# Layer norm sums moved to VectorE, squares one strip ahead, own row sums ahead of the strip's sum, in a four-layer graph network

**Trace summary.** How to read it: one execution, slowest core, us unless ns; L and a number is a source line. 1 busy time by engine, 2 the same in 40 slices (tenths; PEclk the granted TensorE clock), 3 DMA queues, 4 the chain that set the end, 5 groups by cost and what they waited for, 6 DMA issues and landing times.

```text
span 3185.8 us, 37316 instructions
## 1 busy us (share of the span) xinstructions
PE 3151.6 (99%) x16354; PEld 1071.6 (34%) x16354; DVE 1016.1 (32%) x1576; ACT 1117.2 (35%) x895; POOL 28.3 (1%) x68
## 2 busy tenths in 40 slices
PE   7999999999999999999999999999999999999999
PEld 2333333333333333333333333333333333333333
DVE  2732488875487755221110000000000131110103
ACT  6100000000000005556586665576655433333330
POOL 0000000000000000000000000000000000000000
PEclk9999999999999999999999999999999999999999
DMA  9999999889787899888899988899888999999999
GB/s 406 421 368 421 393 400 419 357 348 382 282 348 329 332 341 393 333 328 330 303 386 347 352 331 307 308 398 354 331 330 301 357 398 417 405 408 400 404 408 400
DMA packets 160291, 1160.84 MB, mean 364 GB/s; under 512 B 17792, under 2 KB 18304, under 8 KB 19072
## 3 DMA queue, kind: packets, MB, share of 16 engines
q1 hardware_dynamic: 158544, 1153.77, 91.5%
q10 hardware_dynamic: 1584, 4.69, 0.4%
HBM read 1156.28 MB, written 2.10 MB: 364 GB/s over the span
## 4 chain that ended last, share of the span: by engine, by line
PE 95%; DMA 3%; ACT 2%; DVE 1%; issue 0%; ACTq 0%; DVEq 0%
PE shared_ps L666 70%; PE sum_ps L713 14%; PE shared_ps L713 7%; DMA slots<-adj_units 2%; PE shared_ps L692 2%; PE sum_ps L692 1%; ACT vecs L509 1%; PE post_ps L793 1%; ACT partial L509 0%; DMA resid<-x_rows 0%; PE post_ps L761 0%; PE post_ps L833 0%; ACT slots L607 0%; DVE small L863 0%; DVE small L864 0%
## 5 line engine op out<-in xcount | busy, mean ns | idle before, releaser
L666 PE MATMUL shared_ps<-slots,vecs 128*64 128x512 f32 x10256 | 2221.0, 593 | 2.0 <-DMA slots<-adj_units 1.3
L607 ACT ACTIVATE slots<-slots 128x2048 f32<-128x2048 f32 x541 | 1027.2, 1908 | 880.1 <-PE shared_ps L666 548.5
L666 PEld LDWEIGHTS shared_ps<-slots,vecs 128*64 128x64 f32 x10256 | 733.6, 137 | 1446.1 <-issue 1436.4
L1033 DVE TENSOR_TENSOR slots<-slots 128x2048 f32<-128x2048 f32 x235 | 538.4, 2291 | 29.5 <-DMA slots<-adj_units 7.8
L713 PE MATMUL sum_ps<-slots,vecs 128*64 128x512 f32 x2000 | 441.6, 593 | 0.0
L1011 DVE TENSOR_TENSOR sum_sb<-shared_ps,partial 128x512 f32<-128x512 f32 x35 | 24.2, 692 | 1027.8 <-PE shared_ps L666 1027.8
L713 PE MATMUL shared_ps<-slots,vecs 128*64 128x512 f32 x1432 | 318.7, 595 | 9.0 <-DMA slots<-adj_units 8.5
L713 PEld LDWEIGHTS sum_ps<-slots,vecs 128*64 128x64 f32 x2000 | 142.7, 137 | 279.0 <-issue 276.3
L1002 DVE TENSOR_TENSOR partial<-sum_ps,partial 128x512 f32<-128x512 f32 x59 | 40.8, 691 | 596.1 <-PE sum_ps L713 447.5
L577 ACT ACTIVATE vecs<-partial 128x256 f32<-128x256 f32 x16 | 5.8, 409 | 507.8 <-DVE partial L961 507.8
L713 PEld LDWEIGHTS shared_ps<-slots,vecs 128*64 128x64 f32 x1432 | 100.5, 137 | 213.0 <-issue 184.6
(11 more groups left out here) (92 smaller groups left out, 615.1 us busy)
## 6 DMA issues: line engine op xcount, KB each, us to landing
slots<-adj_units SPq DMA_DIRECT2D x1080, 1024.0 KB, 8.2
partial<-adj_units SPq DMA_DIRECT2D x17, 1024.0 KB, 10.1
vecs<-adj_units SPq DMA_DIRECT2D x3, 1024.0 KB, 28.0
resid<-x_rows ACTq DMA_DIRECT2D x1, 1536.0 KB, 10.2
out_rows<-resid ACTq DMA_DIRECT2D x1, 1280.0 KB, 4.6
out_rows<-resid ACTq DMA_DIRECT2D x3, 256.0 KB, 4.8
weights<-w_pairs ACTq DMA_DIRECT2D x1, 384.0 KB, 8.3
resid<-x_rows ACTq DMA_DIRECT2D x1, 256.0 KB, 4.3
```

Source lines behind the costliest of these rows:

```text
L607: nc.scalar.activation(slot, slot, ACT.Square).then_inc(squared, 1)
L666: last = nc.tensor.matmul(to[i * D:(i + 1) * D, g, :], vecs[:, (k - 1 + g) % 2, col * NT + 2 * q + b, :], slot[:, b, i * BANK:(i + 1) * BA ...
L1033: nc.vector.tensor_tensor(row_sums[:, :, :], first, slot, ALU.add).then_inc(rows_added, 1)
```

**Starting point.**

- median of 3 runs: 3189.28 us (3188.02 to 3189.98)
- the profiled execution: 3187.64 us, span 3185.8 us
- PE (TensorE) busy: 3151.6 us, 99% of the span
- DVE (VectorE) busy: 1016.1 us, 32%
- ACT (ScalarE) busy: 1117.2 us, 35%
- DMA, read from HBM: 1156.28 MB, 364 GB/s over the span
- VectorE's row additions, L1033: 235, mean 2291 ns
- VectorE's sum over features of one strip, 128x512 (L879): 685 ns
- TensorE, one "alone", "own" or "diag" block of four units: 6.87 us
- TensorE, one "shared" or "column" block: 13.73 us

**Task.**

```python
h = relu(layernorm(x)); x = x + L0(h, adj)   # twice: h = tanh(concat([adj @ h, h]) @ W[k])
h = relu(layernorm(x)); x = x + 1.0 - 0.1 * h - 0.01 * sum(h * (adj @ h), axis=1)
h = relu(layernorm(x)); x = x + L2(h)        # three times, w = adj * adj: h = (w @ h) @ W.T + b
h = relu(layernorm(x)); x = x + L3(h)        # a = adj + I, deg = a.sum(1), d = deg ** -0.5
                                             # L3 = (d[:, None] * a * d[None, :]) @ h @ W
```

**Change tried.** Three things. The sum over the features of a strip comes from one VectorE reduction in `mean` instead of eight ScalarE copies with an accumulator. ScalarE's squares of strip n + 1 are issued ahead of the Relu of strip n, and VectorE's mean of n + 1 ahead of the root of n. In the first sweep the additions of an own block for the row sums are made as its units come, ahead of `take_first_sum`, and the fold follows right after it, except in the last strip, where the fold stays in `end_post`.

```diff
--- before.py
+++ after.py
@@ -353,7 +353,6 @@
         dtmp = scratch[:, 2, 0:4 * NTILES].rearrange("p (c t) -> p c t", t=NTILES)
         x_sum, x_dev, neg_mean, x_scale = (dtmp[:, c, :] for c in range(4))
         x_shift = dinv
-        unused = partial[:, 1, 0:LATE_STRIP, :].rearrange("p s (t d) -> p (s t) d", d=D)
         unused_2 = vecs[:, 1, 0:LATE_STRIP * NT, :]
         weights = sb("weights", [P, SWEEPS + 1, P])
         bias_sb = sb("bias_sb", [P, 3, D])
@@ -509,11 +508,6 @@
                     last = nc.scalar.activation(to(t), resid[:, t, :], func, **col)
                 last.then_inc(done_sem, 1)
 
-            def add_up(n):
-                if n < 3:
-                    act.wait_ge(x_loaded[n], 16)
-                by_tile(n, ACT.Copy, x_summed, lambda t: unused[:, t % (LATE_STRIP * NT), :], accum_out=x_sum)
-
             def copy_turned(k, s):
                 to = partial[:, 0, s, :] if k == 1 else turned_sb
                 act.wait_ge(turned, turns_before(k, s) + 1)
@@ -526,12 +520,15 @@
                 nc.scalar.activation(partial[:, 0, s, :], post_ps, ACT.Copy).then_inc(
                     begun_copied, 1)
 
-            add_up(1)
+            def square(n):
+                act.wait_ge(mean_ready, n)
+                by_tile(n, ACT.Square, x_squared, lambda t: unused_2[:, t % (LATE_STRIP * NT), :],
+                        bias=neg_mean, accum_out=x_dev)
+
+            square(1)
             for n in range(1, T):
                 if n + 1 < T:
-                    add_up(n + 1)
-                act.wait_ge(mean_ready, n)
-                by_tile(n, ACT.Square, x_squared, lambda t: unused_2[:, t % (LATE_STRIP * NT), :], bias=neg_mean, accum_out=x_dev)
+                    square(n + 1)
                 act.wait_ge(scale_ready, n)
                 by_tile(n, ACT.Relu, vec_ready, lambda t: vecs[:, 0, t, :], bias=x_shift,
                         scale=x_scale)
@@ -961,9 +958,7 @@
                 nc.vector.tensor_tensor(term, pairs_ps, term, ALU.add).then_inc(post_ended, 1)
                 if s > 1:
                     keep_first(s)
-                if s > 0:
-                    for q in range(NQ):
-                        add_rows(("own", 1, s, s, q))
+                if s == T - 1:
                     fold_rows(T - 1 + s)
 
             def take_first_sum(s):
@@ -1083,6 +1078,9 @@
 
             def mean(n):
                 tiles = slice((T - 1 - n) * NT, (T - n) * NT)
+                if n < 3:
+                    dve.wait_ge(x_loaded[n], 16)
+                nc.vector.reduce_sum(x_sum[:, tiles], resid[:, tiles, :], AX).then_inc(x_summed, 1)
                 dve.wait_ge(x_summed, n)
                 nc.vector.tensor_scalar(neg_mean[:, tiles], x_sum[:, tiles], -1.0 / D, None,
                                         ALU.mult).then_inc(mean_ready, 1)
@@ -1100,19 +1098,19 @@
             first_norm()
             mean(1)
             for n in range(1, T):
-                scale_and_shift(n)
                 if n + 1 < T:
                     mean(n + 1)
+                scale_and_shift(n)
 
             def unit_1(kind, k, s, u, q):
                 key = (kind, k, s, u, q)
-                if kind == "own" and s > 0:
-                    if q == NQ - 1:
-                        take_first_sum(s)
-                elif kind == "own":
+                if kind == "own":
                     add_rows(key)
                     if q == NQ - 1:
-                        fold_rows(0)
+                        if s > 0:
+                            take_first_sum(s)
+                        if s < T - 1:
+                            fold_rows(sum_of(key))
                 elif kind == "column":
                     add_rows(key)
                     if q == NQ - 1:
```

**Forecast.** The prediction took TensorE, busy 99% of the span, to bound the kernel, with gains only where it runs dry in the first sweep. 3189.3 - 3.0 (start) - 4.7 (strip 3) = 3181.6 us, between 3176 and 3187.

**After the run.** New time over old: 0.9981, so close to no change.

The kernel takes 3182.56 us (median of 14 runs, 3181.21 to 3184.3) against 3188.97 us before (14 runs, 3186.89 to 3190.38): 6.4 us less, ratio 0.9981 with a 95% interval of 0.9974 to 0.9988. The profiled execution took 3182.48 us, with a span of 3180.7 us (before 3185.8).

The account below looks back on a forecast made before the run.

Parts of the forecast that it names:

- Step "strip 3": Ahead of strip 3's sum, first sweep: own sums made on landing give back 4.7 us of the 5.1 us lost.
- Step "start": First sweep up to strip 0's diagonal block: limit goes from vectors to loads, block at 100.2 instead of 103.2 us, 3 us gained.
- Step "the loads don't give this back": Between 150 and 206 us: full slots hold loads up anyway (354 GB/s, about 9 us lost), so the start's gain stays.
- Step "behind 430 us slots that come free sooner buy nothing": Behind 430 us: TensorE is solid there, so slots freed sooner gain no time.
- The way to a slower kernel: Strips 4 to 6: VectorE finishes own additions late, TensorE waits about 4.6 us in each, 3195 us; slower had chance 0.04.

**Why the prediction was right, and where it missed.**

The prediction was 3181.6 us in a range of 3176 to 3187; measured were 3182.56 us, 6.4 us less than before (ratio 0.9981, 0.9974 to 0.9988). The chances were 0.6 for faster and 0.36 for within 0.2%; 0.19% faster lies on the border between the two, and the interval covers both.

**The main cause.** TensorE is the bound (busy 99% of the span), and it ran dry ahead of the sum of strip 3 in the first sweep over adj, since 5 us of transfer had been lost at 330 to 340 us. The slots that the next loads wanted held strip 3's first shared units, and VectorE, which has to add them for the row sums, came to them late: it first waited for strip 2's sum and then added and folded that strip's own block. With the own additions made on landing, VectorE reaches them 13.7 us sooner, and the longest wait of a load for VectorE falls from 26.4 to 12.9 us. From 330 to 340 us, before and after (windows; the last number is GB/s):

```profile
330.00:340.00 10.00, 10.00 (x50) 3.33 (x48) 9.72 (x8) 0.00 (x0) 0.00 (x0) 1.00 0.53 198
```

```profile
330.00:340.00 10.00, 10.00 (x50) 3.34 (x48) 5.57 (x4) 0.00 (x0) 0.00 (x0) 1.00 1.01 418
```

TensorE's time from the first shared unit of strip 3 to that of strip 4 fell from 75.0 to 69.7 us, by 5.3 us; the whole profiled span fell by 5.1. The two starts in the chain, before and after:

```profile
312.75 3.65 PE shared_ps L666 x16
...
387.74 3.65 PE shared_ps L666 x16
```

```profile
312.52 3.65 PE shared_ps L663 x16
...
382.19 3.53 PE shared_ps L663 x16
```

With the new order of the row sums in strip 2 alone, and everything else as before, the kernel took 3183.51 us against 3188.28; with it in all strips 3183.68. And with the changed kernel's slots held again by 32 idle copies on VectorE, 14.7 us long, it took 3188.47 us, as long as before the change (3188.74 us beside it), and 3202.03 us with 60 copies, 27.7 us long.

**Step "strip 3": right in mechanism, and nearly in size.** The forecast was that slots freed sooner give back 4.7 of 5.1 us lost ahead of strip 3's sum; the trace shows 5.3 us. The hold was longer than what the loads in flight cover. The last five loads issued before it, from 298 to 307 us, took 26.5 us from issue to landing before the change, ten or eleven units of 1 MB at 2.49 us each:

```profile
slots<-adj_units SPq DMA_DIRECT2D x5, 1024.0 KB, 26.5
```

With 60 idle copies the long wait began at 306.9 us and ended at 347.6, and the transfers ran on at full rate until 328.5 us (GB/s in slices of 1.5 us, from 300 us on):

```profile
GB/s 426 426 431 410 421 421 426 426 421 421 415 410 426 426 421 421 421 421 426 202 76 11 0 0 0 0 0 0 0 0 0 0 87 421 410 410 421 431 437 426
```

So loads already issued kept the transfers going for some 22 us, and by the times of TensorE a hold is free up to 21.3 us. That length was not part of the prediction, which had equated lost transfer with lost time; it happened to hold here, as nothing else was in reserve. With 8.3 us of copies the longest wait was 21.2 us, and nothing was lost (3182.29 us).

**Step "start": right in direction, two and a half times too large.** It forecast that the start goes over from waiting for vectors to waiting for loads, and so it did: the chain of the changed kernel's first 100 us is loads and their issue, and no ScalarE. But the diagonal block of strip 0 was forecast at 100.2 us and began at 102.23 (102.2 to 102.6 in five executions with the new normalisation, 103.2 to 103.8 in three with the old): 1.2 us gained instead of 3. The term that failed is the landing of the 36th unit, the last that TensorE takes ahead of this block: it was put at 98 us, when its bytes and all before it (40.0 MB) have been moved. It landed at 100.25 us, when 41.0 MB had been moved (409 GB/s over 100.25 us): nearly one unit's worth of later loads had been moved before this one was complete. The trace before the change shows the same, as the 36th unit landed at 100.26 us there (issued at 73.46, 26.8 us to landing), so this term could have been read instead of reckoned.

**Step "the loads don't give this back": wrong, in the mean about half of the 1.2 us was lost again.** The argument was that slots are full between 150 and 206 us, so that loads shift with TensorE. But the following dry stretch ends where the loads say: TensorE began strip 3's first shared unit at 312.2 to 312.8 us in three executions with the old normalisation and at 311.3 to 312.5 in five with the new, 0.5 us sooner in the mean. With the normalisation part alone the kernel took 3187.32 us against 3188.28, ratio 0.9995 (0.9986 to 1.0004): 1.0 us by the medians, which the interval doesn't tell from nothing. How much is lost on the way, and why, isn't settled, since the five executions scatter by 1.2 us.

**Step "behind 430 us slots that come free sooner buy nothing": right.** Waits of loads for VectorE between 400 and 640 us fell from 216.1 to 115.2 us in the changed kernel, the longest from 25.2 to 7.7 us (total, times, longest; before, then after):

```profile
SPq L469 <- DVE slots L1033: 216.1, 81, 25.2
```

```profile
SPq L468 <- DVE slots L1028: 115.2, 56, 7.7
```

With the new order in strip 2 alone they stayed at 222.1 us, and it was as fast as with the order new in all strips.

**The way to a slower kernel came close.** It said that VectorE, busy with the own additions, would be late with the sums of three strips, by 4.6 us each. In strip 4 VectorE adds without a break from 404.4 to 461.7 us, and TensorE waited for the sum, but for 0.4 us and in this strip alone (VectorE's timeline, then waits of TensorE from 400 to 720 us, both after):

```profile
404.37 57.40 DVE L1028 TENSOR_TENSOR slots<-slots 128x2048 f32<-128x2048 f32 x24
```

```profile
PE post_ps L790 <- DVE sum_sb L973: 0.4, 1, 0.4
```

Before the change VectorE waited 1.8 us for TensorE at that sum. That slack is used up; that further work of VectorE in strip 4 would go onto the time follows from it, but no run tried it.

**The sum.** 5.3 us in strip 3 and 0.5 us from the start make 5.8 us, less 0.4 us for that new wait 5.4; the two parts timed alone make 4.6 + 1.0 = 5.6 us, and the two profiled executions differ by 5.2 us (3187.64 and 3182.48 us). The measured 6.4 us is above these by 0.8 to 1.2 us; two medians of the kernel before differ by 0.7 (3188.28 and 3188.97 us), and its interval reaches from 3.8 to 8.3 us. The forecast gain of 7.7 us was too high by 2.5 us at the start and too low by 0.6 in strip 3: that it came as near as 1.3 us is in part that these offset each other.

**What to carry to other kernels.**

A ring of slots is released by the slowest of its readers. An engine far from being the bound (VectorE is busy 32% of the span) can still set when transfers stop, if it holds a slot behind a wait for the bound engine; do work that frees buffers when its data lands, and not behind such a wait. Read neither the sum of the waits nor the longest one by itself, but whether TensorE runs dry behind it: 216 us of waits, one of them 25.2 us long, cost nothing from 400 to 640 us, and one wait of 26.4 us cost 5.3 us where TensorE had just been waiting for loads.

When a start goes over from one limit to the next, the gain is the distance to the next limit. Here that was 1.2 us, though ScalarE was busy 13.7 us less in the first 110 us (48.5 instead of 62.1).

**What the runs showed of the hardware that was not expected.**

- A load's place is taken long before it lands: with ten or eleven loads in flight, issue to landing was 26.5 us for 1 MB at 420 GB/s, and 4.9 us for the first load behind the long wait (issued at 334.1 us, before the change). A hold of a slot was free up to 21.3 us. The Trainium skill ("DMA: Bandwidth & Descriptors", section "Measured (HBM→SBUF, 128 partitions, SWDGE, issued from GpSimd)") has 425 GB/s for transfers of 16 MB on one core. The trace comes near it, with 418 to 422 GB/s over stretches of 20 us and more where loads aren't held up, although these are loads of 1 MB each and issued by SyncE.
- With 60 copies TensorE was idle for 8.5 us in a row, from 343.9 to 352.4 us. Its granted clock was 0.90 between 345 and 350 us, 0.50 (the level of 1.2 GHz) between 350 and 355 us, and 0.92 between 355 and 360 us; before that stretch, and in every 5 us from 360 to 375 us, it was 1.00. The first 48 matmuls behind the idle time took 12.18 us, and 48 of the same kind 10.45 us at 1.00. That cost nothing in the end: the stretch up to strip 4's first unit grew, against 32 copies, by just the 12.9 us that the hold grew by, since loads set its end.
